# A scan beside a sign-weight feed-forward layer: the first group's products added by two 512 KB DMAs, the carried first columns computed on VectorE

**Profile.** How to read it: one execution, slowest core, us unless ns; L and a number is a source line. 1 busy time by engine, 2 the same in 40 slices (tenths; PEclk the granted TensorE clock), 3 DMA queues, 4 the chain that set the end, 5 groups by cost and what they waited for, 6 DMA issues and landing times.

```text
span 4304.7 us, 67349 instructions; the slowest of 8 cores (4278.6 to 4304.7 us)
## 1 busy us (share of the span) xinstructions
PE 3813.5 (89%) x18048; PEld 1723.5 (40%) x18048; DVE 3782.3 (88%) x2449; ACT 3083.8 (72%) x7247; POOL 3336.3 (78%) x1950
## 2 busy tenths in 40 slices
PE   3677776699999999999998999989999999989998
PEld 1223332244444444444443444434444344434443
DVE  2988898888898998989988999889888899989997
ACT  3888777888758886688755775478765887667753
POOL 1778787788778887788877887778877788878886
PEclk8989899899999999999999999999999999999999
DMA  6888899888999899998999989988899989998898
GB/s 200 236 265 259 262 315 288 268 204 220 246 262 246 211 229 244 261 233 210 233 267 242 226 222 239 281 222 215 220 246 259 226 218 236 251 245 199 212 235 205
DMA packets 405737, 1028.63 MB, mean 239 GB/s; under 512 B 107216, under 2 KB 107376, under 8 KB 359280
## 3 DMA queue, kind: packets, MB, share of 16 engines
q1 hardware_dynamic: 357264, 681.97, 49.4%
q0 software_dynamic: 46656, 339.76, 40.6%
q10 hardware_dynamic: 1440, 2.58, 0.2%
HBM read 566.72 MB, written 117.70 MB: 159 GB/s over the span
## 4 chain that ended last, share of the span: by engine, by line
DVE 26%; DMA 20%; PE 18%; issue 17%; ACT 12%; POOL 5%; SPq 1%; DVEq 1%; ACTq 1%; POOLq 0%
DVE ps_h L698 20%; PE ps_f L451 16%; DMA acc<-w_t 15%; ACT ps_h L622 3%; POOL Bu L816 2%; DMA wr<-scr_w 2%; ACT Bu L640 2%; DVE w_t L733 2%; ACT wr L588 2%; DVE ps_h L728 1%; DVE xq L751 1%; DVE zf L743 1%; ACT delta L525 1%; ACT hid L665 1%; ACT delta L528 1%
## 5 line engine op out<-in xcount | busy, mean ns | idle before, releaser
L816 POOL TENSOR_TENSOR Bu<-u,bct 128x1022 f32<-128x1022 f32 (+1 forms) x1024 | 2275.9, 2228 | 840.4 <-DVE ps_h L698 837.9
L698 DVE TENSOR_TENSOR_SCAN ps_h<-ps_h,Bu 128x1024 f32<-128x1024 f32 x1024 | 2343.9, 2289 | 152.3 <-ACT Bu L640 76.3
L451 PE MATMUL ps_f<-xn,wr 128*128 128x512 bf16 x8192 | 1860.1, 388 | 194.3 <-ACT wr L588 120.4
L451 PE MATMUL ps_f<-hid,wr 128*128 128x512 bf16 x8192 | 1853.3, 386 | 182.4 <-ACT wr L588 111.7
L622 ACT ACTIVATE ps_h<-delta,negA 128x511 f32<-128x511 f32 x2048 | 1328.7, 680 | 403.2 <-DVE w_t L733 221.8
L451 PEld LDWEIGHTS ps_f<-xn,wr 128*128 128x128 fp8e4 x8192 | 805.9, 99 | 1210.9 <-issue 314.4
L451 PEld LDWEIGHTS ps_f<-hid,wr 128*128 128x128 fp8e4 x8192 | 804.0, 99 | 1194.8 <-issue 297.0
L733 DVE TENSOR_TENSOR w_t<-ps_h,bct 128x1024 f32<-128x1024 f32 x708 | 867.3, 1225 | 222.3 <-DMA acc<-w_t 158.5
L640 ACT ACTIVATE Bu<-st,q,dA 128x1 f32<-128x1 f32 x1536 | 508.3, 378 | 0.0
L613 ACT COPY st<-ps_h 128x2 f32<-128x2 f32 x708 | 109.3, 154 | 537.8 <-DVE w_t L733 458.6
L665 ACT ACTIVATE hid<-ps_f,usc_sb 128x512 bf16<-128x512 f32 x512 | 342.6, 670 | 24.6 <-PE ps_f L451 24.5
(11 more groups left out here) (68 smaller groups left out, 1447.6 us busy)
## 6 DMA issues: line engine op xcount, KB each, us to landing
acc<-w_t POOLq DMA_DIRECT2D x324, 1024.0 KB, 8.9
wr<-scr_w SPq DMA_DIRECT2D x896, 256.0 KB, 5.9
ld<-w SPq DMA_DIRECT2D x129, 512.0 KB, 7.9
ld<-x SPq DMA_DIRECT2D x98, 512.0 KB, 7.3
hid<-w SPq DMA_DIRECT2D x64, 512.0 KB, 6.9
xq<-xt SPq DMA_DIRECT2D x128, 256.0 KB, 6.5
scr_w<-wr SPq DMA_DIRECT2D x128, 256.0 KB, 8.3
scr_y<-xq SPq DMA_DIRECT2D x128, 256.0 KB, 6.7
```

The costliest lines, as they stand in the source:

```text
L451: ins = pe.matmul(ps_f[:, b * 512:(b + 1) * 512], wslot(m)[:, i * 128:(i + 1) * 128], rhs, start=(i == 0 and (j < NJ or q == 0)), stop=(i ...
L698: dve.tensor_tensor_scan(bank, bank, Bu[:, b * 1024:(b + 1) * 1024], 0.0, ALU.mult, ALU.add).then_inc(s_scan, 1)
L816: pool.tensor_tensor(by_state(Bu[:, b * 1024:(b + 1) * 1024])[:, :, t0:TT], uslot(s)[:, t0:TT].unsqueeze(1).to_broadcast([128, 2, TT - t0] ...
```

**Starting point.**

| | us |
|---|---|
| three timed runs | 4298.58, 4353.93, 4743.91 |
| profiled execution, its own time | 4305.73 |
| its span (slowest core; the others 4278.6 to 4296.5) | 4304.7 |
| TensorE busy in the span | 3813.5 (89%) |
| VectorE busy | 3782.3 (88%) |
| ScalarE busy | 3083.8 (72%) |
| GpSimd busy | 3336.3 (78%) |
| window 3200 to 3700 us: TensorE, VectorE, ScalarE, GpSimd busy | 470.20, 453.01, 377.62, 400.63 |
| same window: granted clock, share of the DMA engines busy | 0.98, 0.93 |

**Reference program.**

```python
xn = _layernorm(x)                                    # x: (16, 2048, 2048)
# selective scan, N = 16 states per channel, R = 128
xz = einsum('btd,rd->btr', xn, W_xproj)               # delta_r, B, C
delta = softplus(einsum('btr,dr->btd', delta_r, W_dt) + b_dt)
h = exp(delta * A) * h + delta * B_t * xn_t           # along t
y = sum_n(h * C_t) + xn * D_param
# feed-forward with sign weights, hidden 8192
f = relu(einsum(xn, sign(up)) * up_scale)
f = einsum(f, sign(down)) * down_scale * output_scale
out = x + y + f
```

**Patch.** The first group of a step (pairs 2 and 3) is added to `acc` by two DMAs of half the size, each issued after its own pair's product, and the buffer's two halves are waited for separately. `q0` (u B of the first column) goes away: one VectorE instruction multiplies the 16 carried states by `dA0`, a second adds u B, in place in `dA0` (on the first step of a tile the second is split in two). ScalarE copies two columns per pair into `Bu` where it computed each by an instruction of its own.

```diff
-                for back, half in ((9, 0), (-4, 1)):          # ScalarE
-                    ...
-                        act.wait_ge(s_u, s + 1)
-                        ...
-                        act.activation(q0[:, b + lo:b + hi],
-                                       bct[...][:, lo:hi, 0], AF.Identity,
-                                       scale=uslot(s)[:, 0:1]).then_inc(s_q0, 1)
...
                         if j in (0, 4):
-                            act.wait_ge(s_dA0, carried_steps(s))
-                            act.wait_ge(s_q0, first_no(s, 2 * j))
-                        if j == 0:
-                            act.wait_ge(s_st, st_no(PPS * (s - NDC) + 7))
-                            if s < NDC + SA:
-                                act.wait_ge(s_st0, 3 * (s - NDC) + 3)
-                        for e in range(2):
-                            n = 2 * j + e
-                            o = P % LB * 1024 + e * TT
-                            f = (s % 2) * N + n
-                            act.activation(Bu[:, o:o + 1], st[:, c * N + n:c * N + n + 1],
-                                           AF.Identity, scale=dA0[:, f:f + 1],
-                                           bias=q0[:, f:f + 1]).then_inc(s_put, 1)
+                            act.wait_ge(s_first, first_no(s, 2 * j))
+                        f = (s % 2) * N + 2 * j
+                        act.copy(by_state(Bu[:, P % LB * 1024:(P % LB + 1) * 1024])[:, :, 0],
+                                 dA0[:, f:f + 2]).then_inc(s_put, 1)
...
                         if s < SA:                            # VectorE, before a product
                             if j == 5 and s:
                                 dve.wait_ge(*group_free(3 * s - 1))
+                        elif (3 * s + i - 2) % 3 == 0 and 3 * s + i - 2 >= 3 * SA:
+                            dve.wait_ge(s_dpair[j % 2], 16 * (s - SA + 1))
                         elif j % 2 == 0:
                             dve.wait_ge(*group_free(3 * s + i - 2))
...
+                for back, half in ((11, 0), (-5, 1)):         # VectorE
+                    s, o = divmod(h + back, 32)
+                    if o == 0 and 0 <= s < STEPS and s // NDC % SEQ:
+                        k, c = divmod(s, NDC)
+                        if half and c:
+                            continue
+                        lo, hi = (half * N // 2, (half + 1) * N // 2) if c == 0 else (0, N)
+                        d0 = dA0[:, (s % 2) * N:(s % 2 + 1) * N]
+                        if half == 0:
+                            dve.wait_ge(s_dA0, carried_steps(s))
+                            dve.wait_ge(s_st, st_no(PPS * (s - NDC) + 7))
+                            if s < NDC + SA:
+                                dve.wait_ge(s_st0, 3 * (s - NDC) + 3)
+                            dve.tensor_tensor(d0, d0, st[:, c * N:(c + 1) * N],
+                                              ALU.mult).then_inc(s_cp, 1)
+                            dve.wait_ge(s_u, s + 1)
+                            dve.wait_ge(s_cp, carried_steps(s))
+                        if c == 0:
+                            dve.wait_ge(s_bct[2 * half], 16 * (k + 1))
+                        dve.scalar_tensor_tensor(
+                            d0[:, lo:hi],
+                            bct[:, 0:N * TT].rearrange("p (n t) -> p n t", n=N)[:, lo:hi, 0],
+                            uslot(s)[:, 0:1], d0[:, lo:hi], ALU.mult,
+                            ALU.add).then_inc(s_first, 1)
...
-                s, o = divmod(h - 13, 32)                     # GpSimd
-                if o == 0 and SA <= s < STEPS:
-                    pool.wait_ge(s_w, 8 * s + 4)
-                    pool.dma_start(aslot(s), gslot(s, 0), accum_op=ALU.add).then_inc(s_dadd[0], 16)
+                for at, e in ((9, 0), (13, 1)):
+                    s, o = divmod(h - at, 32)
+                    if o == 0 and SA <= s < STEPS:
+                        pool.wait_ge(s_w, 8 * s + 3 + e)
+                        pool.dma_start(aslot(s)[:, e * 1024:(e + 1) * 1024],
+                                       gslot(s, 0)[:, e * 1024:(e + 1) * 1024],
+                                       accum_op=ALU.add).then_inc(s_dpair[e], 16)
                 s, o = divmod(h - 25, 32)
                 if o == 0 and SA <= s < STEPS:
                     pool.wait_ge(s_w, 8 * s + 6)
-                    pool.wait_ge(s_dadd[0], 16 * (s - SA + 1))
+                    for e in range(2):
+                        pool.wait_ge(s_dpair[e], 16 * (s - SA + 1))
                     pool.dma_start(aslot(s), gslot(s, 1), accum_op=ALU.add).then_inc(s_dadd[1], 16)
```

More of the change, by code:

```diff
@@ L205, in build_nc @@
         dA0 = sb("dA0", [128, 2 * N], F32)
-        q0 = sb("q0", [128, 2 * N], F32)
         wr = sb("wr", [128, NWR * 2048], FP8)
@@ L266, in build_nc @@
         s_zf = [sem("s_zf0"), sem("s_zf1")]
-        s_dadd = [sem(f"s_dadd{i}") for i in range(3)]
+        s_dpair = [sem("s_dpair0"), sem("s_dpair1")]
+        s_dadd = [None, sem("s_dadd1"), sem("s_dadd2")]
         s_xT, s_prj, s_dmm, s_mm = sem("s_xT"), sem("s_prj"), sem("s_dmm"), sem("s_mm")
@@ L282, in build_nc @@
         s_t, s_oadd = sem("s_t"), sem("s_oadd")
-        s_q0, s_dx = sem("s_q0"), sem("s_dx")
+        s_cp, s_first, s_dx = sem("s_cp"), sem("s_first"), sem("s_dx")
         s_wcast, s_lnsum, s_lnvar, s_lnnmr = (sem("s_wcast"), sem("s_lnsum"), sem("s_lnvar"),
@@ L589, in scalar_program @@
                                        saturate=False).then_inc(s_sg, 1)
-                for back, half in ((9, 0), (-4, 1)):
[L592 to L597, removed]
-                        act.wait_ge(s_u, s + 1)
-                        if c == 0:
-                            act.wait_ge(s_bct[2 * half], 16 * (k + 1))
-                        b = (s % 2) * N
-                        act.activation(q0[:, b + lo:b + hi],
-                                       bct[:, 0:N * TT].rearrange("p (n t) -> p n t", n=N)[
-                                           :, lo:hi, 0], AF.Identity,
-                                       scale=uslot(s)[:, 0:1]).then_inc(s_q0, 1)
                 P, o = divmod(h + 5, 4)
@@ L627, in scalar_program @@
                         k, c = divmod(s, NDC)
-                        c = s % NDC
                         if j in (0, 4):
-                            act.wait_ge(s_dA0, carried_steps(s))
-                            act.wait_ge(s_q0, first_no(s, 2 * j))
-                        if j == 0:
-                            act.wait_ge(s_st, st_no(PPS * (s - NDC) + 7))
-                            if s < NDC + SA:
-                                act.wait_ge(s_st0, 3 * (s - NDC) + 3)
-                        for e in range(2):
-                            n = 2 * j + e
-                            o = P % LB * 1024 + e * TT
-                            f = (s % 2) * N + n
-                            act.activation(Bu[:, o:o + 1], st[:, c * N + n:c * N + n + 1],
-                                           AF.Identity, scale=dA0[:, f:f + 1],
-                                           bias=q0[:, f:f + 1]).then_inc(s_put, 1)
+                            act.wait_ge(s_first, first_no(s, 2 * j))
+                        f = (s % 2) * N + 2 * j
+                        act.copy(by_state(Bu[:, P % LB * 1024:(P % LB + 1) * 1024])[:, :, 0],
+                                 dA0[:, f:f + 2]).then_inc(s_put, 1)
                 s, o = divmod(h - 1, 32)
@@ L695, in vector_program @@
                     if k % SEQ:
-                        dve.wait_ge(s_put, N * (carried_steps(s) - 1) + 2 * j + 2)
+                        dve.wait_ge(s_put, PPS * (carried_steps(s) - 1) + j + 1)
                     bank = pair_bank(P)
@@ L797, in gpsimd_program @@
                         if (s - 2) // NDC % SEQ:
-                            pool.wait_ge(s_q0, first_no(s - 2, N - 1))
+                            pool.wait_ge(s_first, first_no(s - 2, N - 1))
                     pool.tensor_tensor(uslot(s), dslot(s), xslot(s), ALU.mult).then_inc(s_u, 1)
@@ L931, in sync_program @@
                     if (k - 1) % SEQ:
-                        sp.wait_ge(s_q0, first_no(NDC * k - 1, N - 1))
+                        sp.wait_ge(s_first, first_no(NDC * k - 1, N - 1))
                     load_bct(k, 0, 8, 0)
@@ L1002, in sync_program @@
                 sp.wait_ge(s_os[i], 16 * (STEPS // 2))
-            for i in range(3):
-                sp.wait_ge(s_dadd[i], 16 * (STEPS - SA))
+            for i in range(2):
+                sp.wait_ge(s_dpair[i], 16 * (STEPS - SA))
+                sp.wait_ge(s_dadd[i + 1], 16 * (STEPS - SA))
         sync_program()
```

**After the run.** The edit cost 3.8% of the run time.

| | before | after |
|---|---|---|
| timed runs, us | 4298.58, 4353.93, 4743.91 | 4488.31 to 4491.56, median 4489.81 |
| span of the profiled execution | 4304.7 | 4487.3 |
| VectorE busy / idle in the span | 3782.3 / 522.4 | 4102.5 / 384.8 |
| ScalarE busy | 3083.8 | 2716.6 |
| TensorE busy | 3813.5 | 3868.8 |

The kernel became slower: ratio 1.0378, interval 1.0221 to 1.0536. VectorE's busy time rose by 320.2 us and its idle time fell by 137.6 us, and the difference of the two is the 182.6 us by which the span grew. TensorE's busy time rose by 55.3 us with the same number of matmuls; the mean granted clock of the slowest core was 0.964 before and 0.949 after.

A forecast was written before the change was run, and what follows sets the result against it. From the second time tile on, VectorE and TensorE together were taken to bound the kernel. VectorE's 98 + 30 - 10 - 38 = 80 us, 55 kept for TensorE, off 4,300 us gave 4,248 us, range 4,185 to 4,335.

The forecast's parts named there:

- four terms: VectorE's sum: 98 (pair 6) + 30 (carried columns) - 10 (pair 4) - 38 (small instructions) = 80 us.
- VectorE's two new instructions of 16 columns: In each of 96 steps, two tiny dependent instructions cost an estimated 0.4 us with their wait, plus 38 us.
- The wait of pair 6's product: Waiting for the first group's adding DMA should go, as its first 512 KB is issued one pair earlier: minus 98 us.
- the next limit: TensorE, busy 470 of 500 us, can give back some 200 us in all; 55 of VectorE's 80 us kept.
- ScalarE's relief: ScalarE loses 390 us of work in carried pairs; 30 of the scan's 57.5 us waits for carried columns should go.
- Pair 4's wait: Its product's wait for the last group's DMA, issued no earlier, stays and may grow by 10 us.
- The way to the slow side: DMA engines, 93% busy, take smaller packets badly; pair 4 and weights wait longer: about 4,400 us; slower by over 2% 0.08.
- The sum itself: For the whole kernel, 55 us kept of VectorE's 80, from the undisturbed 4,300 us, predicted as 4,248 us.

**Why the prediction was wrong.**

Forecast was 4,248 us, a small gain, from a sum of four terms on VectorE; the kernel took 4,490 us.

**The main cause of the slowdown** is the step in which VectorE's two new instructions of 16 columns were priced at 0.4 us together, 38 us in all. They took 326.3 us: the multiplication a mean of 2.77 us, the other 0.52 where it has 16 columns. The 0.4 us was an estimate that no run had shown. Nothing in the instruction is slow. Both of them read two tensors in SBUF, and such an instruction, issued beside a working GpSimd, stood still until the GpSimd instruction had ended and often the next one too, here up to 3.70 us. Shown by four measurements: in the trace all 96 multiplications of the slowest core end 0.03 to 0.04 us after a GpSimd instruction, and the second instruction took 0.24 us at most when none ran beside it and 1.04 at least when one did; with GpSimd made to wait for the two, the same multiplication took a median of 0.17 us and the kernel 4308.35 us at its fastest; with one input taken from PSUM it took at most 0.18 us beside a working GpSimd and the kernel 4291.73 us (the columns computed are then not the real ones, the instructions and their size are); with the carried columns moved but the DMA left whole the kernel was as slow (4494.75 us) as with both. The scans, products and additions that VectorE did in its main loop before all have an input in PSUM. That agrees with the profile before, which shows no such stall (means of 2289 and 1225 ns with GpSimd busy 78% of the time), and so nothing in it gave the price.

The Trainium skill has the rule, in "SBUF — State Buffer", section "Who interferes with whom": a VectorE instruction with two inputs in SBUF and a GpSimd instruction that reads SBUF exclude each other, as the second input comes through a way into SBUF that the two engines share, and the order of issue decides which of them waits. The traces agree with the waiting: a median of 3.04 us beside GpSimd, 0.17 with GpSimd kept still. In the order they show more: in 66 of 96 cases a GpSimd instruction whose record starts after VectorE had begun to wait still went first.

A form with a single input in SBUF (a `tensor_scalar` of 16 columns) was held as long, median 3.04 us; "VectorE: DVE Perf Modes" of the Trainium skill, section "Mode 2×_2P — use both read ports for one tensor", says that such a form, all in SBUF, may use both ways in for its one tensor. The run agrees with it but does not prove this mode: no variant of that form without it was run.

**The wait of pair 6's product** for the first group's DMA was to go, 98 us. It went: sorted by pair, the 147.1 us of waits for the adding DMAs in the trace before are 97.5 us on pair 6 and 49.6 on pair 4; after the change they are 45.8 us, none of it on pair 6. With the split DMA alone they are 52.4 us, 95 less. That split alone, however, made the kernel only about 1% faster (4280.49 to 4295.44 us; ratio 0.9884, interval 0.9714 to 1.0054). Over the same stretch the scan's waits for ScalarE rose by 54 us (57.5 to 101.7, and 8.0 to 17.7), nearly all of it at the second pair of a step. In the case followed back, ScalarE itself waited 7.78 us for TensorE's delta matmul, which was late because TensorE had waited 8.83 us for weights. TensorE's wait for weights rose too, from a mean over the eight cores of 97.6 us to 118.6 (1100 to 4200 us). The prediction had named TensorE as the next limit and cut 80 us to 55; with the split alone 30 us arrived between the fastest runs (4310.40 and 4280.49 us). Why the weights come late, in the queue that issues them or in the DMA engines at 93% busy, was not tried.

**ScalarE's relief** was to bring 30 of the 57.5 us that the scan waits for carried columns. ScalarE lost 367 us of work, near the 390 forecast. The wait, on core 0 over 1100 to 4200 us, was 54.3 us in the kernel before, 98.4 with the split DMA alone, and 51.1 with the split, the moved columns and GpSimd kept still. Beside the split, moving the columns thus went with 47 us less of this wait (30 less in the run with the PSUM input, 68.7 us on that core); whether by ScalarE's shorter work or because VectorE's step is 0.4 us longer was not separated. In the kernel's time it did not arrive: 4280.49 us with the split alone, 4308.35 with the columns moved and GpSimd made to wait for them. The two instructions and that wait cost time of their own; what each of them costs there was not measured apart. In the wait followed back, what came late was not ScalarE's work but delta, from TensorE. That the wait was 17.3 us in the changed kernel is most likely a by-product of the slower VectorE, which gives ScalarE more time.

**Pair 4's wait** was to stay and grow by 10 us. With the split DMA alone it did: sorted by pair, its mean over the eight cores was 41.0 us before and 49.0 then; in the whole change, with its longer steps, it was 45.8 us beside 49.6 before on the same core. Pair 6's was 90 to 103 us on every core before and at most 0.6 after the split.

**The way to the slow side** was named wrongly: DMA engines that take smaller packets badly. The waits that it feared did grow with the split alone, those of pair 4 by 8 us and TensorE's for weights by 21, but the kernel was not slower. 512 KB took a median of 9.4 us to land where 1 MB had taken 8.9, which did not matter, as pair 6 needs only the first half, issued a pair earlier, and pair 7 the second.

**The sum itself** ends 3 us off: 4,300 less 55 is 4,245 us, not 4,248. And without the stall the forecast gain was still not there: with one input from PSUM the kernel took 4291.73 us beside 4303.19 of the kernel before, 11 us less where 52 were forecast. Two terms were off beside the stall: with the split alone the DMA waits fell by 95 us, but the waits for ScalarE rose by 54, and in the run with the PSUM input VectorE spent 41 us on the two instructions and 28 us idle before them, where 38 were forecast for both together.

**What to carry to other kernels.**

Before moving work to VectorE, look where its inputs lie and what GpSimd does at that moment: a VectorE instruction with both tensors in SBUF can cost as much as the GpSimd instructions that it meets, here up to 3.70 us for 16 columns, and only the comparison of the two engines' timelines shows it, since the stall counts as busy time. Put one input in PSUM, or place it where GpSimd is idle or made to wait (here one wait on GpSimd, which delayed its product by 1.9 us in the step looked at, bought back 180 us). And trace a wait to its first cause before paying to relieve the engine that ends it: 367 us less work on ScalarE did not make the kernel faster than the split DMA alone, and in the wait followed back ScalarE was itself waiting for TensorE.

**What the runs showed of the hardware.**

- A product of 16 columns of fp32 on VectorE, both inputs in SBUF: a median of 0.17 us with GpSimd kept still, up to 3.70 us beside it. Between GpSimd instructions that follow each other without a gap the waiting VectorE instruction was mostly not let in: in 66 of 96 cases it waited for a second or third one (in one step for the first, to 3209.78 us, and for the next, to 3211.00), in 29 it was let in before the next one ended.
- With one of two inputs in PSUM the same forms took 0.17 and 0.24 us, with a spread of 3 and 16 ns over 96 and 102 executions, all beside a working GpSimd.
- An adding DMA of 512 KB landed no sooner after its issue than one of 1 MB (9.4 us beside 8.3 in the kernel after and 8.9 in the kernel before, medians of their profiles).
